# Low parts one per step, an end normaliser on GpSimd inside the loop, and a shorter Newton form

**Profile.** How to read it: one execution, slowest core, us unless ns; L and a number is a source line. 1 busy time by engine, 2 the same in 40 slices (tenths; PEclk the granted TensorE clock), 3 DMA queues, 4 the chain that set the end, 5 groups by cost and what they waited for, 6 DMA issues and landing times. The chain is left out here.

```text
span 630.4 us, 14263 instructions; the slowest of 8 cores (626.6 to 630.4 us)
## 1 busy us (share of the span) xinstructions
PE 563.8 (89%) x5396; PEld 393.0 (62%) x5396; DVE 525.1 (83%) x1007; ACT 423.5 (67%) x788; POOL 435.4 (69%) x407
## 2 busy tenths in 40 slices
PE   6987999999999999999999898778878679999896
PEld 5655777777777777676676676564446534444385
DVE  5988899998999999999999999787477977777255
ACT  4898788888879778788787776624423525656543
POOL 0499999999999998898998972056923380893010
PEclk8999999999999999999999999989878959999999
DMA  8855676665665656664664456770000013000000
GB/s 236 219 137 101 127 121 109 137 114 115 126 119 119 123 109 127 112 115 100 129 113 85 86 109 113 121 149 11 2 1 8 10 68 107 29 2 1 1 1 18
DMA packets 165397, 57.21 MB, mean 91 GB/s; under 512 B 155537, under 2 KB 161746, under 8 KB 165330
## 3 DMA queue, kind: packets, MB, share of 16 engines
q1 hardware_dynamic: 165330, 56.31, 44.1%
HBM read 18.00 MB, written 0.26 MB: 29 GB/s over the span
## 5 line engine op out<-in xcount | busy, mean ns | idle before, releaser
L805 PE MATMUL psum<-a_pt,a_v_hi 128*128 128x128 f16 x1152 | 112.2, 219 | 4.7 <-DMA a_pt<-a_halves_big 4.3
L1104 DVE TENSOR_REDUCE a_nmax<-psum 128x1 f32<-128x1024 f32 (+7 forms) x128 | 95.8, 750 | 13.1 <-PE psum L789 12.4
L805 PE MATMUL psum<-a_pt,a_v_lo 128*128 128x128 f16 x576 | 101.4, 219 | 0.0
L805 PEld LDWEIGHTS psum<-a_pt,a_v_hi 128*128 128x128 f16 x1152 | 92.4, 98 | 13.1 <-issue 5.2
L608 POOL TENSOR_TENSOR a_swp<-a_swp,a_sin 128x512 f32<-128x512 f32 x60 | 80.4, 1340 | 12.8 <-ACT a_swp L913 12.8
L616 POOL TENSOR_TENSOR a_rope<-a_swp,a_cosd 128x512 f32<-128x512 f32 x60 | 86.1, 1435 | 3.8 <-issue 0.4
L957 ACT ACTIVATE psum<-psum,a_nmax 128x1024 f32<-128x1024 f32 (+1 forms) x64 | 58.6, 915 | 15.2 <-DVE a_nmax L1104 15.1
L788 PE MATMUL psum<-a_k_hi,a_q_hi 128*128 128x384 f16 (+1 forms) x192 | 62.6, 326 | 3.5 <-POOL a_q_lo L623 1.5
L1099 DVE TENSOR_TENSOR a_halves_big<-psum,a_halves_big 128x1024 f16<-128x1024 f32 (+1 forms) x64 | 64.6, 1009 | 0.1
L788 PE MATMUL psum<-a_k_lo,a_q_hi 128*128 128x384 f16 (+1 forms) x192 | 62.5, 326 | 0.0
L2131 ACT ACTIVATE a_prob<-psum 128x1024 f32<-128x1024 f32 (+3 forms) x64 | 39.3, 652 | 34.5 <-PE psum L2091 22.0
(11 more groups left out here) (324 smaller groups left out, 1650.1 us busy)
## 6 DMA issues: line engine op xcount, KB each, us to landing
a_w_raw<-in_L_attn_Wqkv_dram SPq DMA_DIRECT2D x16, 384.0 KB, 3.5
a_wo_raw<-in_L_attn_Wo_dram SPq DMA_DIRECT2D x1, 2048.0 KB
f_raw<-in_L_ffn_w_dram SPq DMA_DIRECT2D x2, 704.0 KB, 8.5
x<-in_x_dram SPq DMA_DIRECT2D x2, 512.0 KB, 5.7
a_pt<-a_halves_big SPq DMA_TRANSPOSE x64, 4.1
a_pt<-a_halves_small SPq DMA_TRANSPOSE x64, 3.0
a_rope_tab<-in_rope_dram SPq DMA_DIRECT2D x1, 1024.0 KB, 10.2
f_raw<-in_L_ffn_w_gate_dram SPq DMA_DIRECT2D x1, 1024.0 KB, 4.8
```

What stands on the lines that cost most here:

```text
L805: last = pe.matmul(dst, vv[:, b, j, :], turned_block(p, part, j), start=(j == 0 and m == 0), stop=(j == BLOCKS[p] - 1 and m == 2))
L1104: dve.tensor_reduce(nmax[:, b, p:p + 1], scores_row(p), AX.X, ALU.max, negate=True).then_inc(max_done, 1)
```

**Old kernel.**

- time, median of 3 runs: 633.78 us
- profiled execution, its own time: 632.16 us
- its span on the slowest core: 630.4 us (cores: 626.6 to 630.4 us)
- busy share PE, DVE, ACT, POOL: 89%, 83%, 67%, 69%
- stretch 444.0 to 455.8 us: PE, DVE, POOL busy, clock: 9.91, 5.60, 11.37 of 11.80 us, 0.86
- stretch 455.8 to 462.2 us: PE, DVE, POOL busy, clock: 1.90, 6.27, 5.06 of 6.40 us, 0.87
- stretch 462.2 to 472.0 us: PE, DVE, POOL busy, clock: 9.71, 6.63, 0.00 of 9.80 us, 0.73
- stretch 472.0 to 481.0 us: PE, DVE, POOL busy, clock: 7.07, 7.87, 3.64 of 9.00 us, 0.81

**Computes.**

```python
x = x + _layernorm(_L0_attn_ref(_layernorm(x), ...))   # 16 heads, x is (2, 1024, 256)
x = x + _layernorm(_L0_ffn_ref(_layernorm(x), w1, w2, w3))
x = x + _layernorm(_L1_attn_ref(_layernorm(x), wq, wk, wv, wo))
x = x + _layernorm(_L1_ffn_ref(_layernorm(x), w_gate, w_up, w_down))

def _L0_ffn_ref(x, w1, w2, w3):                # weights quantised to -1, 0, 1
    hidden = jax.nn.sigmoid(_bitlinear(x, w1)) * _bitlinear(x, w2)
    return _bitlinear(hidden, w3)              # 256 -> 704 -> 256

def _layernorm(x, axis=-1, eps=1e-05):
    m = jnp.mean(x, axis=axis, keepdims=True)
    v = jnp.var(x, axis=axis, keepdims=True)
    return (x - m) / jnp.sqrt(v + eps)
```

**Patch.** Three things change. The last weights' low parts are made by GpSimd one by one, the piece n waiting for the low part of step 6 + n of the hidden values; scaling and high parts come ahead of them in one run, and the second half's entry shifts now stand behind all pieces. The first half's end normaliser, and the normaliser of the sum that follows it, are made by GpSimd without a root, and VectorE adds the first half's result in two portions in steps 4 and 5 of the second half. The rootless normaliser has another starting constant and polynomial and two Newton rounds for three: 14 counted steps for 18.

```diff
-        self.STEPS = 4 if rooted else 18
+        self.STEPS = 4 if rooted else 14
@@ normaliser_without_root
-        done(pool.tensor_scalar(of(self.ratio), of(self.ratio), -0.5, None, ALU.mult))
-        for n in range(3):
+        for last in range(2):
             done(pool.tensor_tensor(of(self.factor), of(self.guess), of(self.guess), ALU.mult))
             done(pool.tensor_tensor(of(self.factor), of(self.factor), of(self.ratio), ALU.mult))
-            done(pool.tensor_scalar(of(self.factor), of(self.factor), 1.5, None, ALU.add))
-            done(pool.tensor_tensor(of(self.rstd if n == 2 else self.guess), of(self.factor), of(self.guess), ALU.mult))
-        done(pool.tensor_tensor(of(self.sd), mean, of(self.rstd), ALU.mult))
+            done(pool.tensor_scalar(of(self.sd), of(self.factor), *((0.375, -1.25) if last else (-0.703952253, 1.68191409)), ALU.mult, ALU.add))
+            if last:
+                done(pool.tensor_tensor(of(self.sd), of(self.factor), of(self.sd), ALU.mult))
+                done(pool.tensor_scalar(of(self.sd), of(self.sd), 1.875, None, ALU.add))
+            done(pool.tensor_tensor(of(self.rstd if last else self.guess), of(self.sd), of(self.guess), ALU.mult))
+        pool.tensor_tensor(of(self.sd), mean, of(self.rstd), ALU.mult).then_inc(self.product_ready, 1)
+        pool.wait_ge(self.product_ready, g + 1)
         pool.tensor_scalar(of(self.shift), of(self.sd), -1.0, None, ALU.mult).then_inc(self.norm_ready, 1)
@@ normed_ffn, vector
+                if following and ch == 1 and st in (4, 5):
+                    dve.wait_ge(entry_shifted, TPC)
+                    add_scaled_half(dve, e_norms[0], f_norms[0], 0, made_tile, x_tile, e_added[0], st - 4)
...
-        if following:
-            e_norm.normaliser(dve, 0)
-            dve.wait_ge(entry_shifted, TPC)
-            add_scaled(dve, e_norm, f_norm, 0, made_tile, x_tile, e_added)
...
             e_variance(CHUNKS - 1)
-            f_norm.normaliser(dve, 0)
-            f_scaled.vector(dve, 0)
-            e_norm.normaliser(dve, CHUNKS - 1)
+            f_scaled[0].vector(dve, 0)
+            e_norms[1].normaliser(dve, 0)
@@ normed_ffn, gpsimd
             r.x_norm.normaliser_without_root(pool, 0)
+            following.prepare(pool, hid_lo, ST + 1, 0, 3)
+            e_norms[0].normaliser_without_root(pool, 0)
+            following.prepare(pool, hid_lo, ST + 1, 3, 6)
             pool.wait_ge(r.y_norm.norm_ready, 1)
             add_shift(pool, r.y_norm, range(TPC, 2 * TPC), x_tile, r.x_scaled, r_shifted)
-            following.prepare(pool)
+            f_norms[0].normaliser_without_root(pool, 0)
             pool.wait_ge(entry_shifted, TPC)
             pool.wait_ge(r_shifted, TPC)
+            pool.wait_ge(e_norms[0].norm_ready, 1)
+            add_shift(pool, e_norms[0], range(TPC), x_tile, f_scaled[0], shifted)
@@ Attention1.prepare(self, pool, lows_done, since, n0, n1)
+        for n in range(n0, n1):
+            whole, hi, lo = pieces[n]
+            pool.wait_ge(self.high_made, n + 1)
+            pool.wait_ge(lows_done, since + n)
+            pool.tensor_tensor(lo, whole, hi, ALU.subtract).then_inc(self.low, 1)
```

More of the change, by code:

```diff
@@ L135 @@
 class Moments:
-    SEED = float(0x5F3759DF)
+    SEED = float(0x5F1FFFF9)
     def __init__(self, c, name, groups, ctx, eps=0, rooted=True):
-        self.STEPS = 4 if rooted else 18
+        self.STEPS = 4 if rooted else 14
+        self.product_ready = c.sem(f"{name}_product_ready") if not rooted else None
         self.first = groups[0][0]
@@ L148, in __init__ @@
             sb(n) for n in ("sd", "guess", "ratio", "factor", "rstd", "shift"))
-        self.stats_ready, self.var_ready, self.sd_ready, self.step, self.norm_ready = (
-            c.sem(f"{name}_{n}") for n in ("stats_ready", "var_ready", "sd_ready", "step", "norm_ready"))
+        self.stats_ready, self.var_ready, self.step, self.norm_ready = (
+            c.sem(f"{name}_{n}") for n in ("stats_ready", "var_ready", "step", "norm_ready"))
+        self.sd_ready = c.sem(f"{name}_sd_ready") if rooted else None
     def statistics(self, dve, i, rows):
@@ L292, in add_scaled, with add_scaled_half @@
     x_norm.variance(dve, g)
+def add_scaled_half(dve, y_norm, x_norm, g, y_tile, x_tile, added, half):
+    t0, t1 = y_norm.groups[g]
+    n0, n1 = half * (t1 - t0) // 2, (half + 1) * (t1 - t0) // 2
+    dve.wait_ge(y_norm.step, (g + 1) * y_norm.STEPS)
+    for n in range(n0, n1 + 1):
+        if n < n1:
+            dve.scalar_tensor_tensor(out=x_tile(t0 + n), in0=y_tile(t0 + n), scalar=y_norm.rstd[:, t0 + n:t0 + n + 1],
+                                     in1=x_tile(t0 + n), op0=ALU.mult, op1=ALU.add).then_inc(added, 1)
+        if n > n0:
+            dve.wait_ge(added, (t1 - t0) * g + n)
+            x_norm.statistics(dve, t0 + n - 1, x_tile(t0 + n - 1))
+    if half == 1:
+        x_norm.variance(dve, g)
 def add_shift(pool, y_norm, tiles, x_tile, x_scaled, done):
@@ L308, in __init__ @@
         self.x_tile = lambda i: x[:, order[i]:order[i] + 1, :]
-        y_tile = lambda i: y[:, order[i]:order[i] + 1, :]
-        self.y_tile = (lambda i: y_from[:, i:i + 1, :]) if y_from is not None else y_tile
+        self.y_tile = (lambda i: y_from[:, i:i + 1, :]) if y_from is not None else (lambda i: y[:, order[i]:order[i] + 1, :])
         self.y_norm = Moments(c, f"{name}_y", groups, ctx, y_eps, rooted)
         self.x_norm = Moments(c, f"{name}_x", groups, ctx, 0, rooted)
-        self.y_scaled = Scaled(c, f"{name}_ys", self.y_norm, self.y_tile, y_tile)
         self.x_scaled = Scaled(c, f"{name}_xs", self.x_norm, self.x_tile, lambda i: xn[:, i:i + 1, :])
@@ L325, in add_half @@
     def add_half(self, dve, g, half):
[L327 to L338, removed]
+        add_scaled_half(dve, self.y_norm, self.x_norm, g, self.y_tile, self.x_tile, self.added, half)
     def add(self, dve, g):
@@ L1384, in normed_ffn @@
     r = Residual(c, f"{name}_r", x, y, xn, order, TPC, FIRST, CHUNKS, y_eps, ctx, start and start.y, not entered)
-    e_norm = Moments(c, f"{name}_e", by_chunk, ctx, 0 if following else 1)
+    e_norms = [Moments(c, f"{name}_e{ch}", [group], ctx, 0 if following else 1, ch == CHUNKS - 1) for ch, group in enumerate(by_chunk)]
     result_shifted = [sem(f"result_shifted{i}") for i in range(0 if following else NT)]
@@ L1389, in normed_ffn @@
     turned, hi_ready, lo_ready = (sem(n) for n in ("turned", "hi_ready", "lo_ready"))
[L1390 to L1393, removed]
+    gate_made, up_made, sig_ready, hid_ready, hid_hi, hid_lo = (
+        sem(n) for n in ("gate_made", "up_made", "sig_ready", "hid_ready", "hid_hi", "hid_lo"))
+    gate_ready = None if sigmoid_only else sem("gate_ready")
+    down_made, y_ready = (sem(n) for n in ("down_made", "y_ready"))
+    e_added = [sem(f"e_added{ch}") for ch in range(CHUNKS)]
+    shifted = sem("shifted")
     if following:
-        f_norm = Moments(c, f"{name}_f", by_chunk, ctx)
-        f_scaled = Scaled(c, f"{name}_fs", f_norm, x_tile, lambda i: xn[:, i:i + 1, :])
-        f_turned, f_hi, f_lo = (sem(n) for n in ("f_turned", "f_hi", "f_lo"))
+        f_norms = [Moments(c, f"{name}_f{ch}", [group], ctx, 0, ch == CHUNKS - 1) for ch, group in enumerate(by_chunk)]
+        f_scaled = [Scaled(c, f"{name}_fs{ch}", f_norms[ch], x_tile, lambda i: xn[:, i:i + 1, :]) for ch in range(CHUNKS)]
+        f_turned, f_hi, f_lo, entry_shifted, r_shifted = (sem(n) for n in ("f_turned", "f_hi", "f_lo", "entry_shifted", "r_shifted"))
     def hidden(j, s):
@@ L1496, in tensor @@
             c.keep_clock(pe, 1, 14)
-            turn_pairs(pe, 0, f_scaled, f_lo, f_turned)
+            turn_pairs(pe, 0, f_scaled[0], f_lo, f_turned)
             c.keep_clock(pe, 1, 6)
@@ L1501, in tensor @@
             following.project(pe, 1)
-            turn_pairs(pe, 1, f_scaled, f_lo, f_turned)
+            turn_pairs(pe, 1, f_scaled[1], f_lo, f_turned)
             pe.wait_ge(f_lo, GRP * CHUNKS)
@@ L1505, in tensor @@
             following.project(pe, 3)
-            pe.wait_ge(e_added, NT)
+            pe.wait_ge(e_added[1], TPC)
             following.values(pe, 0)
@@ L1557, in scalar @@
         c.load_roots(act)
-        e_norm.root(act, 0)
         if not following:
-            act.wait_ge(e_norm.norm_ready, 1)
-            act.wait_ge(e_added, 1)
-            act.activation(x_tile(0), x_tile(0), ACT.Identity, bias=e_norm.shift[:, 0:1]).then_inc(result_shifted[0], 1)
-        else:
-            f_norm.root(act, 0)
-            e_norm.root(act, CHUNKS - 1)
-            f_scaled.scalar(act, 0)
+            e_norms[0].root(act, 0)
+            act.wait_ge(e_norms[0].norm_ready, 1)
+            act.wait_ge(e_added[0], 1)
+            act.activation(x_tile(0), x_tile(0), ACT.Identity, bias=e_norms[0].shift[:, 0:1]).then_inc(result_shifted[0], 1)
+        else:
+            f_scaled[0].scalar(act, 0)
             high_pairs(act, 0, in_chunk, f_turned, f_hi)
-            f_norm.root(act, 1)
-            f_scaled.scalar(act, 1)
```

(55 more changed lines are left out.)

**Outcome.** Run time went up by 1.2%.

The kernel after took 641.76 us (median of 4 runs, 638.28 to 643.34), the kernel before 634.18 us beside it. The ratio is 1.0125, 95% interval 1.0085 to 1.0164. Forecast were 633.4 us and a range up to 636.4 us. The profiled execution of after took 638.28 us. A few of the timed runs fell into a state in which one die's clock is lower; the ratios here leave them out.

A forecast was written before the change was run, and what follows sets the result against it. The prediction took a chain across engines (VectorE releasing TensorE, the second half awaiting normalised, transposed rows) as the bound; 5 us and 2 us gained against 3 us and about 4 us lost gave net zero: 633.4 us, range 630.8 to 636.4.

The forecast's parts named there:

- 5 us gained from spreading GpSimd's low parts: In the loop: VectorE's 5.67 us operation, about 5 us of stall, breaks into pieces of at most 1.2 us, mostly hidden.
- The shorter Newton form was to start the second half 2 us earlier: GpSimd normaliser drops 3 of 19 instructions; VectorE's 0.96 us wait goes and the second half starts some 2 us earlier.
- VectorE was to wait some 3 us: Inside the loop, VectorE waits some 3 us for the first half's end normaliser, behind GpSimd's third low part.
- GpSimd's chain was to be about 4 us longer: Low part 1.2 us, four shifts 3.66 us and next normaliser 4.6 us precede ScalarE's normalising; about 4 us given back.
- The normalising behind the loop was forecast at 475.3 to 477.0 us: Start of ScalarE's normalising after GpSimd's queue, against 475.76 us before; net zero within 1 us.
- What follows is unchanged: Everything behind the start of ScalarE's normalising was expected to stay as before.
- the strongest way to a slower kernel: VectorE's additions collide with GpSimd's large low part; TensorE, idle before its last down products, falls to low clock: 636.5 us.

**Why the prediction was wrong.**

**The cause.** The kernel got slower because the change gave GpSimd two normalisers that the path needs, and put them into its queue behind work that nothing waited for yet. A kernel with these two normalisers back behind the loop on ScalarE and VectorE, with VectorE's additions and the earlier place of ScalarE's root going back with them, and with the shorter Newton form and the spread low parts kept, took 631.91 us, 0.9941 of the kernel before, while the whole change took 1.0125 of it. Measured on every core from the block's first gate product to the second attention's first masking operation, the stretch was 71.6 us before, 79.7 us after and 70.3 us with the normalisers back.

**What failed: 5 us gained from spreading GpSimd's low parts.** The forecast added up 5 us and 2 us gained against 3 us and 4 us lost, net zero. I had read a VectorE operation of 5.67 us and 4.52 us of TensorE idle time from the page of the kernel before and credited about 5 us for removing them. The page is of the slowest core. The other seven cores of the same execution have no such stall (TensorE waits 0.16 us on core 3 at that place), its next core ended only 0.3 us earlier, and no VectorE low part over 3 us stood in the profile of the kernel with the shorter Newton form alone, where GpSimd's low parts also stand in one run: one core in sixteen. With the low parts spread, the part from the second half's start to the normalising took 24.6 us, in one run 24.3 us. So the gain was near zero on a usual core, and the costs below stood unpaid. How often the stall makes a core the slowest in other executions is not shown.

**Up to the normalising the rest of the sum came out, in part by luck.**
- The shorter Newton form was to start the second half 2 us earlier: 20.2 us became 18.2 us. (Its instructions came every 0.35 us, not 0.34: 6.35 us in 18 intervals.)
- VectorE was to wait some 3 us for GpSimd's normaliser in the loop: 3.80 us.
- GpSimd's chain was to be about 4 us longer. From VectorE's last low part to the normalising 7.5 us became 9.6 us, so only 2.1 us. But VectorE's additions with their statistics, which the forecast named without giving them a term of their own, took 3.4 us inside the loop, and the rest of that half got 1.4 us shorter. These errors nearly cancel.
- The normalising behind the loop was forecast at 475.3 to 477.0 us against 475.76, that is 50.7 to 52.4 us behind the first gate product on that core's clock. It came 50.5 us behind it, the median of after. But before the change it came 44.6 us behind it on the median core and only on the page's core at 51.2. Held against a usual core and without the 5 us, the forecast's own terms give +5 us; measured were +5.9 us.

**"What follows is unchanged" missed 2.1 us.** The change also moved ScalarE's root for the second half's end normaliser behind its normalising and high parts. VectorE then waited 3.12 us for it on the slowest core (up to 3.95 us on others) with its low parts queued behind, and TensorE 2.02 us ahead of the first projection. From the first to the second normalising 8.4 us became 10.5. With that root alone moved forward they were 8.6 us, the whole stretch fell from 79.7 to 77.1 us and the ratio was 1.0066. The full change has this reordering, which the abridged diff leaves out; I had not priced it. TensorE's clock has a share here too: with the root moved forward the first projection came 3.9 us behind the normalising on the four cores at a clock of 1.00, and 5.2 to 5.7 us on the four at 0.50 to 0.57.

**What set the end inside the chain.** After the change TensorE was idle 5.03 and 1.44 us before its last down products and made 28 of them in 6.04 us at a clock of about 0.5 on the slowest core, against 3.23 us on a usual core before. I had named this low clock, set off by VectorE's additions colliding with GpSimd's low part, as the strongest way to a slower kernel, at 636.5 us. The low clock came, but behind the wait for the normaliser: two additions took 0.88 and 1.05 us, so they hardly collided. And it was not the main cause. With VectorE's additions behind the loop the down products ended 8.9 us earlier at full pace and the stretch fell by only 1.7 us: ScalarE then waited for GpSimd, whose queue of normaliser, three low parts (1.4 us the longest), four shifts (3.65 us) and the next normaliser (4.4 us) ran without a gap. With that next normaliser ahead of the four shifts, and TensorE's stall of 5.04 us left as it was, the stretch fell by 3.2 us to 76.4; there the down products ended 0.2 us behind the start of the normalising, so they were the next limit. With the end normaliser behind the first low part instead of the third VectorE's wait fell from 3.80 to 1.03 us and the stretch by 3.0 us to 76.7.

These gains overlap and no kernel had all of them at once, so how much each is worth beside the others is open.

**What to carry to other kernels.**

The profile's page is of the slowest core: before crediting the removal of a stall, look whether the other cores have it, and measure from a milestone of each core. When work that others wait for is moved to a spare engine, what counts is its place in that engine's in-order queue; work needed later belongs behind it. A seen idle time or a low clock on TensorE is worth only what is left until the next wait behind it.

**What the runs showed of the hardware.**

- **VectorE and GpSimd hold each other up where both read two SBUF tensors.** VectorE's low part (two SBUF inputs) took 0.68 us alone and 1.11 us beside GpSimd's third low part; a GpSimd low part of 1.16 us took 1.60 us beside VectorE's additions; VectorE's product (one input in PSUM) stayed at 0.65 to 0.69 us. On core 6 of the kernel before one such operation lasted 5.67 us, about as long as GpSimd's run of six (456.32 to 460.85 us), while on the other cores two low parts in a row took 2.77 us together, so the two engines took turns. By the Trainium skill, GPSIMD Engine Reference, Key points, the two engines share SBUF interfaces and contend when VectorE's instruction has two SBUF inputs; these rows agree. Why only one of sixteen core traces has an operation that was held up for the whole run is open.
- **A tiny GpSimd instruction costs its start.** The normaliser's operations on 128x4 values follow each other by 0.28 us while their records last 0.20 us. VectorE's operations on the same tiles follow each other by 0.20 us. By the Trainium skill, GPSIMD Engine Reference, section 3.1, a GpSimd instruction passes two dispatch steps in software where VectorE's passes one; the longer spacing agrees. So two normalisers of 16 instructions each are 9 us of GpSimd's queue.
- **TensorE's clock after an idle stretch.** On core 2 of the changed kernel it fell to 0.51 in the stretch behind 5.03 us of idle time with only four products before the next 1.44 us; where the down products had waits of 0.53 and 0.95 us it stayed high (3.23 us for 28).
- **The clock can differ between cores that do the same.** In the kernel before TensorE was idle 2.29 us ahead of the first transposes behind the loop on core 3 and on core 7 alike. The granted clock from there to the first projection was 0.64 on core 3 and 1.00 on core 7, and twelve filler products took 2.71 and 1.50 us. What decides it is open.
